# A decoder layer on one core: cross-attention weights by a second exponential in place of sum, reciprocal and multiply

## What was changed

Weights by a second exponential.

The score of a unit stays in PSUM, and the weight is exp(score - max - log(sum)). A first exponential (ACT) goes to SBUF with the heads innermost; DVE sums it in one reduction; ACT takes the log of the sum twice, as float32 and as a float16 high half; POOL subtracts the two for the low half; PE adds minus both halves to the score in PSUM, by four products with a float16 minus identity; a second exponential writes the weights, and POOL forms the low halves of all 16 heads. The adding tree, the reciprocal and the multiplication are gone, and DVE's share of the low halves. Three score slots take PSUM banks 0 to 5; value products stay in bank 6, and the rest (output projection, layer norm, expert scores) shares bank 7, so that the centred rows are copied to SBUF by ACT and the scores by DVE. The scale of the scores is multiplied into the query weights and biases once. A combined table of log and exponential is loaded at ACT's start. The loops are unrolled.

```diff
+        minus_ident16 = sb("minus_ident16", [128, 128], F16)
...
-        xe = xe_f32[:, 0:2 * XH * 64].rearrange("p (s h q) -> p s h q", s=2, h=XH)
-
-        xs8 = xn_hi[:, 0:2, :].rearrange("p b t -> p (b t)").bitcast(F32).rearrange("p (h q) -> p h q", h=8)
-        xs4 = sb("xs4", [128, 4, 64], F32)
-        xs2 = sb("xs2", [128, 2, 2, 64], F32)
-        xsum = sb("xsum", [128, 64], F32)
-        xrec = sb("xrec", [128, 2, 64], F32)
+        xe = xe_f32[:, 0:2 * XH * 64].rearrange("p (s q h) -> p s q h", s=2, h=XH)
+
+        xsum = sb("xsum", [128, 2, 64], F32)
+        xlog = sb("xlog", [128, 2, 64], F32)
+        xlog_hi, xlog_lo = sb("xlog_hi", [128, 2, 64], F16), sb("xlog_lo", [128, 2, 64], F16)
+        xscore = sb("xscore", [128, TT, E], F32)
...
+        UNITS = UL + UM
+        TILES = UM // 2
+
+        def weights_of(w):
+            if w < UL:
+                return left, left_hi, left_lo, slice(64 * w, 64 * w + 64)
+            n = (w - UL) // 2
+            return xa[n % 2], xa_hi[n % 2], xa_lo[n % 2], slice(64 * (w % 2), 64 * (w % 2) + 64)
+
+        def slot_of(w):
+            return ps[:, 2 * (w % 3):2 * (w % 3) + 2, :]
 
...
-            def sum_heads(w, slot, first=False):
-
-                pool.wait_ge(x_exp, w + 1)
-                e = xe[:, slot, :, :]
-                pool.tensor_tensor(xs8[:, :, :], e[:, 0:8, :], e[:, 8:16, :], ALU.add).then_inc(x_tree, 1)
-                pool.wait_ge(x_tree, 2 * w + 1)
-                pool.tensor_tensor(xs4[:, :, :], xs8[:, 0:4, :], xs8[:, 4:8, :], ALU.add).then_inc(x_tree, 1)
-                pool.wait_ge(x_tree, 2 * w + 2)
-                if not first:
-                    pool.wait_ge(x_add, w - 1)
-                pool.tensor_tensor(xs2[:, slot, :, :], xs4[:, 0:2, :], xs4[:, 2:4, :], ALU.add).then_inc(x_sum, 1)
-
-            def weights_low(w, a, hi, lo, cols):
-                pool.wait_ge(x_norm, w + 1)
-                pool.tensor_tensor(lo[:, 8:16, cols], a[:, 8:16, cols], hi[:, 8:16, cols],
-                                   ALU.subtract).then_inc(x_lo_p, 1)
-
...
+            for w in range(UNITS + 1):
+                if w < UNITS:
+                    pool.wait_ge(x_log, 2 * w + 2)
+                    if w >= 2:
+                        pool.wait_ge(x_shift2, w - 1)
+                    pool.tensor_tensor(xlog_lo[:, w % 2, :], xlog[:, w % 2, :], xlog_hi[:, w % 2, :],
+                                       ALU.subtract).then_inc(x_lo, 1)
+                if w == 0:
+                    continue
+                a, hi, lo, cols = weights_of(w - 1)
+                pool.wait_ge(x_exp2, w)
+                for heads in (slice(0, 8), slice(8, 16)):
+                    pool.tensor_tensor(lo[:, heads, cols], a[:, heads, cols], hi[:, heads, cols],
+                                       ALU.subtract).then_inc(x_low, 1)
...
+            act.preload_act_table_set("natural_log_exp_and_others")
...
-            def exp_unit(w, slot, first=False):
+            def exp_first(w):
+                if not 0 <= w < UNITS:
+                    return
                 act.wait_ge(x_shift, w + 1)
-                if not first:
-                    act.wait_ge(x_norm, w - 1)
-                act.activation(xe[:, slot, :, :], ps[:, 2 * slot:2 * slot + 2, :].rearrange(
-                    "p a (h q) -> p (a h) q", q=64), ACT.Exp, scale=XD ** -0.5).then_inc(x_exp, 1)
-
-            for w in range(2):
-                exp_unit(w, w, first=True)
-            with act.Fori(0, UL // 2 - 1) as it:
-                for j in range(2):
-                    exp_unit(2 * it + 2 + j, j)
-
-            def out_tile(b, q):
-                act.wait_ge(x_pv, 4 * b + q + 1)
-                act.activation(xo[:, q, :], ps[:, 6, 128 * q:128 * q + 128], ACT.Copy).then_inc(x_out, 1)
+                if w >= 2:
+                    act.wait_ge(x_sum, w - 1)
+                act.activation(xe[:, w % 2, :, :], slot_of(w).rearrange("p a (h q) -> p q (a h)", q=64), ACT.Exp).then_inc(x_exp, 1)
+
+            def log_sum(w):
+                if not 0 <= w < UNITS:
+                    return
+                act.wait_ge(x_sum, w + 1)
+                if w >= 2:
+                    act.wait_ge(x_shift2, w - 1)
+                act.activation(xlog_hi[:, w % 2, :], xsum[:, w % 2, :], ACT.Ln).then_inc(x_log, 1)
+                act.activation(xlog[:, w % 2, :], xsum[:, w % 2, :], ACT.Ln).then_inc(x_log, 1)
+
+            def exp_second(w):
+                if not 0 <= w < UNITS:
+                    return
+                act.wait_ge(x_shift2, w + 1)
+                n = (w - UL) // 2
+                if n >= 2:
+                    act.wait_ge(x_pv, n - 1)
+                a, hi, lo, cols = weights_of(w)
+                act.activation(a[:, :, cols], slot_of(w).rearrange("p a (h q) -> p (a h) q", q=64), ACT.Exp).then_inc(x_exp2, 1)
+
...
+            for w in range(UNITS + 2):
+                n, since = w - UL - 6, w - 2 * UL - 4
+                if n >= 0 and n % 2 == 0:
+                    out_tile(n // 2)
+                if since >= 0:
+                    b = since // 8
+                    if since % 8 == 1:
+                        turned_out(b)
+                    if since % 8 == 3:
+                        squares_3(b)
+                    if since % 8 == 4:
+                        logs_3(b)
+                        scale_3(b)
+                exp_first(w - 1)
+                exp_second(w - 2)
+                log_sum(w - 1)
...
+            dve.tensor_scalar(xw_q[:, :, :], xw_q[:, :, :], XD ** -0.5, None, ALU.mult).then_inc(xq_scaled, 1)
+            dve.tensor_scalar(xb_qk[:, 0, :], xb_qk[:, 0, :], XD ** -0.5, None, ALU.mult).then_inc(xq_scaled, 1)
...
-            def max_heads(w, slot, first=False):
+            def max_heads(w):
+                if w >= UNITS:
+                    return
                 dve.wait_ge(e_done, w + 1)
-                if not first:
+                if w >= 2:
                     dve.wait_ge(x_shift, w - 1)
-                dve.tensor_reduce(xm[:, slot, :], ps[:, 2 * slot:2 * slot + 2, :].rearrange(
-                    "p a (h q) -> p q (a h)", q=64), AX_X, ALU.max).then_inc(x_max, 1)
-
-            def weights(w, slot, a, hi, lo, cols, free=None):
-                dve.wait_ge(x_sum, w + 1)
-                dve.tensor_tensor(xsum[:, :], xs2[:, slot, 0, :], xs2[:, slot, 1, :], ALU.add).then_inc(x_add, 1)
-                dve.wait_ge(x_add, w + 1)
-                dve.reciprocal(xrec[:, slot, :], xsum[:, :]).then_inc(x_rec, 1)
-                dve.wait_ge(x_rec, w + 1)
-                if free is not None:
-                    dve.wait_ge(x_pv, free)
-                dve.tensor_tensor(a[:, :, cols], xe[:, slot, :, :],
-                                  xrec[:, slot, :].unsqueeze(1).broadcast_to([128, XH, 64]), ALU.mult).then_inc(x_norm, 1)
-                dve.wait_ge(x_norm, w + 1)
-                dve.tensor_tensor(lo[:, 0:8, cols], a[:, 0:8, cols], hi[:, 0:8, cols],
-                                  ALU.subtract).then_inc(x_lo_d, 1)
-
...
+                dve.tensor_reduce(xm[:, w % 2, :], slot_of(w).rearrange("p a (h q) -> p q (a h)", q=64),
+                                  AX_X, ALU.max).then_inc(x_max, 1)
+
+            def sum_heads(w):
+                if not 0 <= w < UNITS:
+                    return
+                dve.wait_ge(x_exp, w + 1)
+                if w >= 2:
+                    dve.wait_ge(x_log, 2 * w - 2)
+                dve.tensor_reduce(xsum[:, w % 2, :], xe[:, w % 2, :, :], AX_X, ALU.add).then_inc(x_sum, 1)
 
...
+            def keep_scores(b):
+                dve.wait_ge(scored, b + 1)
+                dve.tensor_copy(xscore[:, b * KT:(b + 1) * KT, :],
+                                ps[:, 7, 0:KT * E].rearrange("p (t e) -> p t e", t=KT)).then_inc(kept, 1)
...
+            for w in range(UNITS + 3):
+                since = w - 2 * UL - 4
+                if since >= 0:
+                    if since % 8 == 2:
+                        resid_3(since // 8)
+                    if since % 8 == 5:
+                        norm_3(since // 8)
+                    if since % 8 == 6:
+                        keep_scores(since // 8)
+                max_heads(w)
+                sum_heads(w - 1)
...
-            def energies_left(w, slot, cols, first=False):
-
-                if not first:
-                    pe.wait_ge(x_exp, w - 1)
+            def energies(w):
+                if w >= UNITS:
+                    return
+                if w >= 3:
+                    pe.wait_ge(x_exp2, w - 2)
+                slot = slot_of(w)
                 for h in range(XH):
-                    for b in range(B):
-                        o = ps[SLP * b:SLP * b + SLP, 2 * slot + h // 8, 64 * (h % 8):64 * (h % 8) + 64]
-                        ks = slice(B * 128 + SLP * b, B * 128 + SLP * b + SLP)
-                        last = mm(o, keys[:, h, ks], queries[:, h // 4, bass.ds(b * T + cols, 64)], h % 8 == 0, False)
```

(209 more changed lines are left out.)

9 lines of the change are left out of this document (2 added, 7 removed).

## The program it belongs to

```python
# query: (4, 512, 128); key, value: the context (4, 154, 128); 16 heads of 8
Q = query @ Wq_w.T + Wq_b
K = key @ Wk_w.T + Wk_b
V = value @ Wv_w.T + Wv_b
...
scale = 1.0 / jnp.sqrt(jnp.float32(HEAD_DIM))
energy = jnp.einsum('bhqd,bhkd->bhqk', Qh, Kh) * scale
attn = jax.nn.softmax(energy, axis=1)
out = jnp.einsum('bhqk,bhkd->bhqd', attn, Vh)
```

## The kernel as it stood

| | |
|---|---|
| time, median of 3 runs (range) | 738.07 us (735.99 to 738.17) |
| profiled execution: time, span | 740.44 us, 738.6 us |
| mean granted TensorE clock | 0.825 of full speed |
| busy over the span: PE, DVE, ACT, POOL | 81%, 74%, 45%, 60% |
| chain of waits from 525 to 565 us, by line | POOL L374 25.3%, L380 25.1%, L376 14.7%, L384 12.3% + 9.2%, issue 17.1% |
| units of cross-attention, exponential (L565) | 40, busy 40.9 us, idle before them 131.6 us |
| ScalarE table loads | 1.283 us each |

### Profiler output for the unedited kernel

How to read it: one execution, slowest core, us unless ns; L and a number is a source line. 1 busy time by engine, 2 the same in 40 slices (tenths; PEclk the granted TensorE clock), 3 DMA queues, 4 the chain that set the end, 5 groups by cost and what they waited for, 6 DMA issues and landing times.

```text
span 738.6 us, 18064 instructions
## 1 busy us (share of the span) xinstructions
PE 601.4 (81%) x7604; PEld 358.1 (48%) x7604; DVE 544.1 (74%) x820; ACT 334.6 (45%) x468; POOL 444.9 (60%) x307
## 2 busy tenths in 40 slices
PE   5879999999999999999999984436666878464695
PEld 2525656566665656666565422225555656341231
DVE  2757778778777877877771587999999999965432
ACT  3525565555656555565652462122224242425641
POOL 4105766676676667667676006999999999810000
PEclk9759999999999999999999996555566565655589
DMA  8031332332332333223320000000000000000001
GB/s 273 0 86 45 87 76 62 82 85 62 72 87 66 71 81 88 65 67 88 78 54 2 0 1 2 2 0 3 1 2 2 2 2 2 1 2 0 1 14 43
DMA packets 32881, 32.47 MB, mean 44 GB/s; under 512 B 5313, under 2 KB 30754, under 8 KB 32802
## 3 DMA queue, kind: packets, MB, share of 16 engines
q1 hardware_dynamic: 32802, 31.33, 17.0%
HBM read 5.04 MB, written 1.05 MB: 8 GB/s over the span
## 4 chain that ended last, share of the span: by engine, by line
PE 51%; DVE 23%; POOL 14%; issue 6%; ACT 4%; DMA 1%; DVEq 0%; SPq 0%; POOLq 0%; ACTq 0%
PE ps L1032 48%; DVE m_q L780 5%; POOL xn_hi L374 4%; POOL xs L380 4%; POOL xs L376 2%; DVE xm L846 2%; DVE xsum L851 2%; PE ps L1176 2%; DVE r L857 2%; POOL r L384 2%; POOL xn_lo L384 1%; DVE parts L736 1%; DVE xe L736 1%; DVE xrec L853 1%; DMA xT<-in_x 1%
## 5 line engine op out<-in xcount | busy, mean ns | idle before, releaser
L351 POOL TENSOR_TENSOR r<-r 128x1024 f16<-128x1024 f32 x128 | 239.6, 1893 | 136.2 <-ACT r L495 136.2
L780 DVE TENSOR_REDUCE m_q<-ps 128x2 f32<-128x1024 f32 x128 | 156.3, 1221 | 62.1 <-PE ps L1032 62.1
L1032 PE MATMUL ps<-r 96*128 96x64 f16 (+3 forms) x1536 | 171.8, 282 | 18.4 <-ACT xe L565 16.9
L495 ACT ACTIVATE r<-ps 128x1024 f32<-128x1024 f32 x128 | 126.2, 1011 | 67.8 <-PE ps L1032 67.8
L1032 PEld LDWEIGHTS ps<-r 96*128 96x128 f16 (+3 forms) x1536 | 85.9, 115 | 94.9 <-issue 27.2
L1032 PE MATMUL ps<-v_hi,r 128*128 128x65 f16 x2048 | 103.9, 194 | 0.4 <-POOL r L351 0.4
L1032 PEld LDWEIGHTS ps<-v_hi,r 128*128 128x128 bf16 (+1 forms) x2048 | 97.9, 97 | 7.9 <-issue 6.8
L565 ACT ACTIVATE xe<-ps 128x1024 f32<-128x1024 f32 x40 | 40.9, 1023 | 131.6 <-DVE r L857 70.8
L1032 PE MATMUL ps<-v_lo,r 128*128 128x64 f16 x1024 | 99.7, 192 | 0.0
L1032 PEld LDWEIGHTS ps<-v_lo,r 128*128 128x128 bf16 x1024 | 93.5, 98 | 0.2
L374 POOL TENSOR_TENSOR xn_hi<-xe 128x512 f32<-128x512 f32 x40 | 50.5, 1263 | 48.5 <-ACT xe L565 48.4
(11 more groups left out here) (196 smaller groups left out, 1198.3 us busy)
## 6 DMA issues: line engine op xcount, KB each, us to landing
r<-parts SPq DMA_DIRECT2D x96, 128.0 KB, 2.5
r<-xe SPq DMA_DIRECT2D x96, 128.0 KB, 2.4
xT<-in_x SPq DMA_DIRECT2D x4, 256.0 KB, 4.2
r<-m_row SPq DMA_DIRECT2D x64, 1.0 KB
out_T<-xT SPq DMA_DIRECT2D x4, 256.0 KB
r<-in_wq SPq DMA_DIRECT2D x1, 512.0 KB, 6.0
r<-in_wk SPq DMA_DIRECT2D x1, 512.0 KB, 6.8
r<-in_wv SPq DMA_DIRECT2D x1, 512.0 KB, 7.6
```

The lines of the kernel that those rows point to most:

```text
L351: pool.tensor_tensor(prob_lo[:, h, tiles, :], prob[:, h, tiles, :], prob_hi[:, h, tiles, :], ALU.subtract).then_inc(lo_pool, 1)
L495: act.activation(prob[:, h, 2 * half:2 * half + 2, :], st[half], ACT.Exp, scale=DH ** -0.5).then_inc(exp_done[half], 1)
L780: dve.tensor_reduce(m_q[:, slot, :, q], ps[:, 5:7, :], AX_X, ALU.max).then_inc(max_done, 1)
L1032: return pe.matmul(o, lhsT, rhs, start=start, stop=stop, skip_group_check=True)
```

## Timing with the edit

Change in run time: -5.2%.

The changed kernel takes 698.15 us (median of 4 runs, 696.07 to 702.13) against 737.08 us (median of 4, 735.99 to 738.17): the ratio is 0.9478 with a 95% interval of 0.9431 to 0.9525. The profiled executions took 696.07 us (span 694.2 us) after the change and 740.44 us (span 738.6 us) before it. The one of before lies above the timed runs of its kernel, so the traces differ by 44.4 us where the medians differ by 38.9.

The account below looks back on a forecast made before the run. POOL and DVE together were taken to bound cross-attention. From 738 us, shorter units save 42, fill and drain cost 5, and table loads save 3, giving 698 us, with 8 in 10 between 676 and 722.

Parts of the forecast that it names:

- That POOL would set the unit at 3.8 us: Cross-attention: POOL, with two low halves of 1.48 us and a short subtraction, sets about 3.8 us a unit with waits.
- That the chain between second exponentials "fits into that": Cross-attention: one second exponential through log, low half and product to the next, about 3.6 us, fits within the unit.
- Fill and drain, +5 us: Start and end of cross-attention: the longer chain of a unit costs some 5 us.
- That PE becomes the densest engine and its clock is mostly full: Cross-attention: PE densest, by estimate 3.2 us a unit at full clock, which holds mostly, with some half-clock stretches.
- The strongest rival: Cross-attention: clock stays at 0.50, PE's 4.9 us a unit become 5.2 with waits, kernel about 755 us; chance of slower 0.06.
- The combined table, 3 us: Around the layer norms: the combined table saves about 3 us of table loads of 1.283 us.
- The prices of DVE and ACT: Cross-attention, each unit: DVE maximum 1.21 us, sum the same by estimate, about 2.7; ACT two exponentials of 1.02, about 3.2.
- The gain in the units: Cross-attention: 40 units, each going from 4.84 to 3.8 us, save 42 us.

## Looking back

### Why the prediction was right in its time and not in its mechanism

The prediction was 698 us (676 to 722), and 698.15 us were measured. The direction and the engines relieved were right; three of its steps were not and a fourth only as a sum. Their errors largely cancelled; that the time came out this close is luck.

- **The main cause.** In cross-attention a unit went from 4.83 to 3.96 us, 34 us over 39 intervals. Before, DVE had the maximum, the last addition, the reciprocal, the multiplication and half of the low halves in each unit, busy 28.48 of 30 us, in turn with POOL's three adding steps and its low half, busy 29.06 of 30 us. After, DVE has two reductions of 1.21 us and POOL 2.4 us of work. That a cheaper sum alone does not give this was shown on the kernel before: with POOL's adding steps replaced by one reduction on DVE, POOL forming all low halves, and reciprocal and multiplication left on DVE, it took 748.18 us with the heads innermost and 752.51 us with the queries innermost, against 735 us, at 5.07 and 5.12 us a unit. Of these, 0.67 us are the cost of stepping across the heads in either form; the 4.4 us that would be left, an estimate, are still not 3.96. The second exponential with the old adding steps, the third score slot alone and the unrolled loops alone were not tried.
- **That POOL would set the unit at 3.8 us: wrong.** The low halves were taken at their 1.48 us of before and measured 1.04 us; with the 0.31 us for the log's low half POOL has 2.4 us a unit and waits 48.0 of 105 us for the log. The 1.48 us go with an overlap with DVE's work: in the kernel before with the combined table loaded, one execution shows the same instruction at 1.04 us where it starts behind DVE's own low half and at 1.49 us where it overlaps it. In the two kernels in which DVE forms no low halves any more it takes 1.04 us, with reciprocal and multiplication still on DVE. No run changed that overlap alone.
- **That the chain between second exponentials "fits into that": wrong, and it is what sets the pace.** The ring leads from one second exponential over the energies of a later unit, value products and log products, in PE's order, to the next, and takes 3.23 or 4.43 us in turn where the clock is full. About 3.6 us had been counted, without the value products. In the longer one PE waits until POOL, behind the log's subtraction, has formed the first low half (1.04 us), and the log products stand behind that wait in PE's order. Putting the log products ahead of the value products on PE, with no work taken away, brought the kernel to 679.29 us, and a unit of the main part from 4.18 us (31 intervals between second exponentials, 476.59 to 606.19 us) to 3.55 us (475.59 to 585.63 us). The units of the left keys, without value products in the ring, already took 3.13 us (451.55 to 476.59 us).
- **Fill and drain, +5 us: wrong in sign.** From the last maximum to the first operation on the expert scores it was 15.1 us before (634.74 to 649.80) and is 11.1 us now (597.38 to 608.46). With the combined table alone in the kernel before it was 14.9 us (628.80 to 643.74), so table loads are not the reason. From the first maximum to the first weights it grew, but by 0.9 us only, from 7.7 to 8.6 us.
- **That PE becomes the densest engine and its clock is mostly full: right.** From 530 to 560 us PE is busy for 27.63 of 30 us at a granted clock of 0.89, against 0.68 before. The strongest rival, a clock that stays at 0.50, units of 5.2 us and a kernel of 755 us, showed itself only in stretches: 0.50 from 549 to 555 us, right behind one of PE's waits, with units of 5.30 and 5.14 us.
- **The combined table, 3 us: right as a sum, and far too small as a role.** The load alone, put into the kernel before, gained 3.2 us (1.1 to 5.3). Taken out of the changed kernel it left 770.95 us in its one run, slower than before: every unit then gets a load of 1.28 us ahead of its logs, and nearly every one another ahead of its next exponential, and takes 5.61 us. The prediction counted the loads that were there and not those that a log between two exponentials would bring. The Trainium skill, "ScalarE: Activation LUTs", section "Table sets: the hidden batching unit", states that a log followed by an exponential needs one load, since one set has both. That holds here only where this set is loaded by name at the start; left to themselves the loads alternated, 76 of them at the two lines.
- **The prices of DVE and ACT: right.** The sum took 1.21 us, an exponential 1.02, a log 0.25.

The sum of the prediction, -42 + 5 - 3 = -40 us, stands against 38.9 us by the medians. In the traces, whose first is from a longer execution than its kernel's median, it is -34.0 for the units, -3.3 ahead of them and -7.1 behind them. The gain in the units was overrated by 8 of 42 us, and what lies outside them was put at +2 where it was about -10 in the traces. The 34.0 us are no exact figure: a traced execution of the kernel before with only the table load added had units of 4.74 us instead of 4.83, and the difference of 3.8 us lay where neither had a load.

### What to carry to other kernels

Adding up each engine's work for a unit gives a floor, not the pace: when no engine is full, follow one result around the ring of buffers, and see what else stands in an in-order queue between its two ends, since an order there was worth 17 to 19 us with no work removed. A duration read from a trace holds for what ran beside it: the same subtraction on POOL took 1.49 us where it overlapped DVE's and 1.04 us where it did not. Before a function is put between two others on ScalarE, look at which tables the trace already reloads between them. A sum over a middle axis had its stride to pay for somewhere, in the sum itself or in the multiplication that read the same data (1.90 us instead of 1.22 either way), so choose the layout for the engine that is on the path.

### What the runs showed of the hardware

- DVE's float32 reads of SBUF that jump at each element take 1.90 us for 128x1024, whether by a reduction or a multiplication, where those in order take 1.21 to 1.23 us: 0.67 us more. The maximum that jumps by 64 elements in PSUM takes 1.22 us, no more than the sum in order in SBUF, and ACT's exponential takes 1.02 us in either order. The Trainium skill, "Vector Engine (DVE) Microarchitecture Reference", section "5.2 Measured stream behaviour on trn2", has 1.73 against 1.054 ns for a column when one source hops by 4 KiB at each element; an estimate from that page is 1024 x 0.68 ns = 0.69 us. This case's traces agree for SBUF with 0.67 us, at the smaller steps of 16 elements (the multiplication) and 64 elements (the reduction).
- The same instruction took longer where POOL and DVE overlapped in certain work: the subtraction that forms a low half takes POOL 1.04 us where DVE's own has ended and 1.49 us where the two overlap, and a 64-element addition on DVE took 0.33 or 1.14 us in the same execution. In the changed kernel, where DVE has two reductions a unit, the subtraction on POOL takes 1.04 us all 80 times.
- A wait of PE can cost more than its length: in the changed kernel PE was busy for 1.88 of 3 us, then the granted clock was at 0.50 from 549 to 555 us, and PE was busy for all of those 6 us. With the log products moved ahead, PE was busy for 86.47 of 90 us, and the clock stayed at 1.00 through them.
